# Two transformer layers on eight cores: fp32 scores in four 32-row bands, layer 1 by key tiles, one written-out timetable

**Trace summary.** The page is one execution under the profiler, slowest core; times in us unless marked ns, Lnnn a source line. Parts: engine busy times, 40 slices in busy tenths (PEclk is TensorE's granted clock), DMA queues, the critical chain, the costliest instruction groups (busy, mean ns, idle before and its releaser), DMA issues.

```text
span 239.6 us, 4263 instructions; the slowest of 8 cores (219.9 to 239.6 us)
## 1 busy us (share of the span) xinstructions
PE 203.8 (85%) x1553; PEld 145.0 (61%) x1553; DVE 130.2 (54%) x365; ACT 112.4 (47%) x210; POOL 95.4 (40%) x100
## 2 busy tenths in 40 slices
PE   6699805887989799999998999989777978997994
PEld 2453502465667587777796768876666544555483
DVE  3567923589868927565837366741423365542321
ACT  2223102377777745458657385850121117876041
POOL 2314970546795699036995086600110200000020
PEclk9979865588888868888888888888688999999999
DMA  5889999299999943345444220000000000000000
GB/s 120 230 255 303 250 211 218 57 270 381 359 324 324 361 131 99 97 158 132 135 125 142 55 79 1 3 0 0 0 3 0 0 0 3 0 3 1 0 3 22
DMA packets 15611, 29.07 MB, mean 121 GB/s; under 512 B 1888, under 2 KB 5600, under 8 KB 14944
## 3 DMA queue, kind: packets, MB, share of 16 engines
q1 hardware_dynamic: 15584, 28.73, 41.4%
HBM read 25.45 MB, written 0.13 MB: 107 GB/s over the span
## 4 chain that ended last, share of the span: by engine, by line
PE 63%; DVE 14%; issue 8%; ACT 5%; DMA 5%; POOL 2%; SPq 1%; DVEq 0%; POOLq 0%; ACTq 0%
PE psE L638 14%; PE psD L698 9%; PE psD L712 9%; PE psC L657 8%; PE psS L630 8%; DMA tiles<-in_bias 3%; PE psD L679 3%; DMA res<-in_x 2%; ACT prob L491 2%; PE psS L612 2%; PE psD L725 2%; DVE work L830 2%; DVE tiles L883 1%; PE psC L604 1%; ACT tiles L483 1%
## 5 line engine op out<-in xcount | busy, mean ns | idle before, releaser
L417 POOL TENSOR_TENSOR tiles<-tiles,mask_neg 128x512 f32<-128x512 f32 x64 | 75.4, 1205 | 27.7 <-DMA tiles<-in_bias 18.9
L491 ACT ACTIVATE prob<-psE 128x512 f32<-128x512 f32 x80 | 47.7, 596 | 44.7 <-PE psE L638 44.2
L875 DVE CUSTOM_DVE_ANT_0 tiles<-psS,tiles 128x512 f32<-128x512 f32 x64 | 43.7, 686 | 40.1 <-PE psS L630 32.6
L638 PE MATMUL psE<-ident,tiles 128*128 128x128 f32 x256 | 46.7, 315 | 5.8 <-DVE tiles L883 4.2
L638 PEld LDWEIGHTS psE<-ident,tiles 128*128 128x128 f32 x256 | 35.0, 159 | 17.3 <-issue 7.2
L483 ACT ACTIVATE tiles<-tiles,rmax 128x512 f32<-128x512 f32 x52 | 37.3, 719 | 15.4 <-DVE rmax L875 15.3
L432 POOL TENSOR_TENSOR rstd<-var_eps,neg_half 128x1 f32<-128x1 f32 x9 | 4.9, 549 | 96.2 <-DVE var_eps L898 96.2
L630 PE MATMUL psS<-qk 96*128 96x512 bf16 x64 | 29.0, 456 | 8.1 <-issue 5.7
L657 PE MATMUL psC<-prob,vx 128*32 128x128 f32 x640 | 24.5, 301 | 2.6 <-ACT prob L491 2.6
L657 PEld LDWEIGHTS psC<-prob,vx 128*32 128x32 f32 x640 | 18.5, 119 | 8.8 <-ACT prob L491 6.3
L698 PEld LDWEIGHTS psD<-hT,w 128*128 128x128 f32 x160 | 22.5, 222 | 1.8 <-issue 1.4
(11 more groups left out here) (108 smaller groups left out, 233.6 us busy)
## 6 DMA issues: line engine op xcount, KB each, us to landing
tiles<-in_bias SPq DMA_DIRECT2D x64, 256.0 KB, 4.7
w<-in_w SPq DMA_DIRECT2D x4, 1024.0 KB, 9.2
qk<-work SPq DMA_DIRECT2D x12, 256.0 KB, 7.6
rows<-in_rows SPq DMA_DIRECT2D x1, 1024.5 KB, 8.0
wqk<-in_wqk SPq DMA_DIRECT2D x2, 512.0 KB, 8.7
res<-in_x SPq DMA_DIRECT2D x1, 512.0 KB, 5.8
prob<-in_wada SPq DMA_DIRECT2D x1, 512.0 KB, 6.7
wv<-in_wv SPq DMA_DIRECT2D x2, 256.0 KB, 8.8
```

The lines of the kernel that those rows point to most:

```text
L417: pool.tensor_tensor(tiles[:, i % RING, :], tiles[:, i % RING, :], mask_neg[:, t, :], ALU.add).then_inc(masked, 1)
L491: act.activation(prob[:, g % PROBS, j, 0:w, :].rearrange("p k q -> p (k q)"), psE[:, n % 2, 0:w * P], ACT.Exp, scale=-1.0)\
L638: mm = pe.transpose(psE[:, n % 2, k * P:(k + 1) * P], tile[:, k * P:(k + 1) * P], ident[:, :])
L875: dve.tensor_tensor_reduce(tile, psS[:, n % 2, 0:plan.keys(n) * P], other, 1.0, -3e38, ALU.add, ALU.max, rmax[:, n:n + 1]).then_inc(s_drai ...
```

**Starting point.**

| | us |
|---|---|
| median of 3 runs | 232.17 (231.65 to 234.02) |
| profiled execution, longest span (core 7) | 239.6 |
| its die 0: median span of four cores | 223.3 |
| core 3, the longest span of die 0 | 224.7 |
| core 3: PE, DVE, ACT, POOL busy | 182.1, 132.3, 111.8, 97.0 |

**Computes.**

```python
# layer 0, per batch element: src 512x256, 16 heads of 16
emb = silu(sin_emb(timestep)) @ W_ada + b_ada          # scale, shift: 256 each
x = ln(src) * (1 + scale) + shift
scores = (x@Wq+bq)/4 @ (x@Wk+bk).T + attention_bias    # 16 x 512 x 512 of bias, fp32
probs = softmax(where(src_mask, -inf, scores))
x = x + (probs @ (x@Wv+bv)) @ Wo + bo
x = x + gelu2(ln(x)*g2 + beta2 @ W1 + b1) @ W2 + b2    # gelu2(v) = v*sigmoid(1.702 v), 1024 wide
# layer 1, causal, no bias
h = ln(x)*gamma1 + beta1
x1 = x + softmax(causal(h@Wq @ (h@Wk).T / 4)) @ (h@Wv) @ Wo + bo
x2 = x1 + gelu(ln(x1)*gamma2 + beta2 @ W1 + b1) @ W2 + b2
return x + gate * (x2 - x)
```

**Modification.** The whole program is written anew with the same division of work between the cores. What differs:

- **Scores of layer 0** are fp32 products over 32 rows: four heads lie in the four 32-row bands, and a quad's four matmuls write banks 0 to 3. The 32 rows of a band hold two heads of 16; `qT0` has one copy for each of the two with the other head's 16 rows zeroed. No bf16 parts and no rearranging DMAs are left. ScalarE's `sort_heads` orders the weight columns.
- **Layer 1** goes by pairs of query tile and key tile for all 16 heads (`scores16` to `gather16`) with a running maximum. A part's maxima are merged with the earlier ones, what was summed so far is scaled by `alpha` (`rescale16` on GpSimd), and the new part is added. The causal mask of a diagonal pair is added by four bf16 matmuls.
- **Odd cores** take the layer-0 tiles in the order 0, 3, 1, 2.
- **Banks** 4 to 7 serve all other products, by a written-out list.
- **Order**: every stage of both kinds of core has a number in a written-out `TIMETABLE`; engines still run their shares in order. `hold_warm` is gone; a warm-up of 22 matmuls at the start stays (before 18, 4 and 6).
- **Opening**: x comes in two halves, the first mask tile alone, four small loads go by ScalarE's queue. The Q projection is made per tile (`queries0`) rather than for all rows at once.
- The row forms of the condition are made by four transposes, not by two 512-column products.

```diff
-Q_ROLE = [0, 0, 1, 0, 2, 1]
-K_ROLE = [0, 1, 0, 2, 0, 1]
...
-WARM_UP = 18
+WARM_UP = 22
...
+TILES = [[0, 1, 2], [0, 3, 1, 2]]
+QUERIES = [list(range(SPLIT)), list(range(SPLIT, T))]
...
+TIMETABLE = [
...
+        'scores': '30 54 77 99 134 164 194 223 264 295 325 356 380 404 439 468',
...
+        'inner': '271 285 431 456 559 574 603 611 708 710',
...
+        'outer': '314 343 476 490 585 592 619 624 712 715',
...
+        'scores16': '539 580 623 662',
+        'reduce16': '542 547 552 555 586 588 591 594 625 626 627 636 666 669 672 674',
+        'merge16': '595 639 676',
...
+        'values16': '634 647 675 694',
...
+        'finish16': '698',
...
-                    pe.matmul(psS[:, n % 2, 0:w], q, k, start=True, stop=True).then_inc(s_filled, 1)
...
+                def scores(n):
+                    t, c2, side = plan.quads[n]
+                    pe.wait_ge(done["keep_queries0"], plan.nth["keep_queries0", t])
+                    pe.wait_ge(done["keep_keys0"], plan.nth["keep_keys0", c2])
+                    wait_scored("scores", n)
+                    slot = plan.tiles.index(t) % 2
+                    for j in range(G):
+                        band = slice(j * QW, (j + 1) * QW)
+                        mm = pe.matmul(psum[:, j, :], qT0[band, slot, side, c2, :], kT0[band, c2, :], start=True, stop=True)
+                    mm.then_inc(done["scores"], 1)
...
+                def scores16(t, k):
...
+                    if t == k:
+                        for j in range(G):
+                            pe.matmul(psum[:, j, :], ident_b[:, :], later[:, :, :].rearrange("p b n -> p (b n)"), start=True, stop=False)
+                    for b in range(G):
+                        c2, side = divmod(b, SIDES)
+                        for j in range(G):
+                            band = slice(j * QW, (j + 1) * QW)
+                            mm = pe.matmul(psum[:, j, b * P:(b + 1) * P], qT1[band, q, side, c2, :], kT1[band, c2, k * P:(k + 1) * P], start=t != k, stop=t != k or b == G - 1)
+                    mm.then_inc(done["scores16"], 1)
...
+                def reduce16(t, k, j):
...
+                    dve.tensor_reduce(dst, psum[:, j, :].rearrange("p (b n) -> p b n", b=G), AX_X, ALU.max).then_inc(done["reduce16"], 1)
...
+                def merge16(t, k):
...
+                    settle(dve.tensor_tensor(run_max[:, m, :], part_max[:, m, :], run_max[:, m - 1, :], ALU.max))
+                    finish(dve.tensor_tensor(part_max[:, m, :], run_max[:, m - 1, :], run_max[:, m, :], ALU.subtract), "merge16", t, k)
...
+                def sub16(t, k, j):
...
+                    dve.tensor_tensor(tile16[:, slot, j, :].rearrange("p (b n) -> p b n", b=G), psum[:, j, :].rearrange("p (b n) -> p b n", b=G),
+                                      run_max[:, m, j * G:(j + 1) * G].unsqueeze(2).to_broadcast([P, G, P]), ALU.subtract).then_inc(done["sub16"], 1)
...
+                def turn16(t, k, j):
...
+                    for b in range(G):
+                        mm = pe.transpose(bank[:, b * P:(b + 1) * P], tile16[:, slot, j, b * P:(b + 1) * P], ident[:, :])
+                    mm.then_inc(done["turn16"], 1)
...
+                def exp16(t, k, j):
...
+                    act.activation(prob[:, slot, j, :, :].rearrange("p b q -> p (b q)"), bank_of(plan, "turn16", t, k, j), ACT.Exp).then_inc(done["exp16"], 1)
...
+                def values16(t, k):
...
+                            mm = pe.matmul(bank[j * QW:(j + 1) * QW, b * P:(b + 1) * P], vx[1][:, k, v_at:v_at + QW],
+                                           prob[:, slot, 2 * high + low, SIDES * c2 + side, :], start=True, stop=True)
+                    mm.then_inc(done["values16"], 1)
...
+                def activate(u, h):
...
+                    if l:
+                        load_tables(TABLES_GELU)
...
-                def hold_warm(n, count):
-
-                    if n:
-                        pe.wait_ge(s_drained, n)
-                    for _ in range(count):
-                        pe.matmul(psS[:, 0, :], later[:, 0:P], later[:, :], start=True, stop=True)
```

More of the change, by code:

```diff
@@ L108, in __init__ @@
[L108 to L166, removed]
-                at(s + 25.3, "add_heads_bias", t)
-                at(s + 26.2, "keep_v", t)
-            else:
-                at(s + 19.9, "store", t)
@@ new lines, in __init__ @@
+        for stage in self.order:
+            seen[stage[0]] = seen.get(stage[0], 0) + 1
+            self.nth[stage] = seen[stage[0]]
+        at = {stage: i for i, stage in enumerate(self.order)}
+        self.users = {
+            "bank": {"keys0": [(0,), (1,)], "queries0": tiles, "values0": [(0,), (1,)], "condition_rows": [()], "turn": steps, "values": quads,
+                     "turn_context": quads, "turn_channels": units, "output": units, "turn_rows": self.norms, "inner": pieces, "outer": units,
+                     "keys1": tiles, "queries1": queries, "values1": tiles, "turn16": of_bands, "values16": parts, "turn_ctx16": parts},
+            "prob": {"values": quads, "values16": parts}, "tile16": {"part": parts}, "ctxd": {"unit": units}, "xn": {"norm": self.norms},
+            "hT2": {"unit": units}, "inner_u": {"piece": pieces}, "gT": {"piece": pieces}, "hT1": {"tile": tiles}, "raw16": {"part": parts},
+        }
@@ new lines, in two_layers, with first_use, freed @@
+        done = {name: sem(f"{name}_done") for name in sorted({stage[0] for plan in plans for stage in plan.order})}
+        N_MADE = 6
+        begun = set()
+        def first_use(eng, semaphore):
+            fresh = (eng, semaphore) not in begun
+            begun.add((eng, semaphore))
+            return fresh
+        def freed(plan, pool, *user):
+            last = plan.before[pool, user]
+            return [] if last is None else [(done[plan.freed(pool, last)[0]], plan.nth[plan.freed(pool, last)])]
@@ L454, in _ @@
+                run(plan, {f.__name__: f for f in (inv_x, inv_std, add_mask, modulate, after_norm, set_x1, rescale16)})
             branch(pool, part, program)
@@ L739, in _ @@
+                run(plan, {f.__name__: f for f in (ada_col, turn_x, keys0, queries0, values0, condition_rows, scores, turn, values, turn_context, turn_channels,
+                                                   output, turn_rows, inner, outer, keys1, queries1, values1, scores16, turn16, values16, turn_ctx16)})
             branch(pe, part, program)
```

1354 lines of the change are left out of this document (778 added, 576 removed), and 142 rows, old and new, of tables (PLACES, TIMETABLE).

**Outcome.** Run time went down by 9.1%.

The changed kernel takes 211.57 us (median of 4 runs, 209.3 to 214.4), the one before 232.27 in the same session (231.65 to 234.02). The ratio is 0.909, with a 95% interval of 0.903 to 0.916: about 21 us or 9% faster. The forecast was 212, in a range of 201 to 225. In some executions of every kernel one die shows a lower clock and the time is longer; medians and ranges here are of all executions, ratios and their intervals of the undisturbed ones alone.

The account below looks back on a forecast made before the run. TensorE (PE) was taken as the bound after the opening. Even cores summed 25 + 160 + 19.2 + 1 to 205, odd cores came to 205.4; plus 7.5 around the span gave 212.9, stated as 212, range 201 to 225.

Parts of the forecast that it names:

- From span to time: Whole kernel: what lies around the longest span stays at 7.5 us, so 205.4 becomes 212.9, stated as 212.
- the first turn at about 25: Opening: the first turned tile comes at about 25 us instead of 37.4, a gain of 12.5; bounds 22 and 29.
- A quad at 1.15, leaving it at 0.15: Layer-0 scores: four fp32 matmuls take 1.15 us plus 0.15 for leaving the group, 1.3 against 0.88 before.
- A part at 1.7: Layer-1 scores: 16 fp32 matmuls of 128 columns in four bands take 1.7 us, between 1.06 and 3.4.
- Even cores, 150.3 us of PE at 94%: Even cores, first turn to last attention: 150.3 us of TensorE work, 94% busy, takes 160 us; span 205.
- The bias tiles keep up: Bias-tile transfers: first 31 tiles with weights, some 16 MB, need 50 us, while the 31st turn comes at 68.
- Odd cores: Odd cores: layer-0 attention ends at 134 us, the serial last part takes 14.5, the whole sum is 205.4.
- The clock: Tail at half TensorE clock after the fillers go: costs 3 us on odd cores, 1 on even; bounds 0 and 9.
- Table loads: ScalarE's alternation of gelu and exponential: two more table loads in all, with ScalarE no bound.
- The first rival: Whole timetable: packs far better, PE 98% or more and a part at 1.06; time 199 to 205, chance 0.2.
- The second rival: Packing stays at 85 to 88%, with new waits for the banks; 220 to 230 us, chance 0.2 shared with the slow-tail case.
- the fourth: Tail: all its last 30 us run at 1.2 GHz, 9 us more, 219 to 222; chance 0.2 shared with the bank-wait case.

Follow-up runs that it names:

- the experiment: Against the changed kernel, SyncE issues the five layer-1 weight loads behind later bias tiles: 207.67 us, ratio 0.896 to the kernel before.

**Why the prediction was right, and where not.**

The time was right to 0.4 us. That closeness is luck: the forecast span after, 205.4, was 4.7 below the 210.1 measured, and what lies around a span was put 5.6 too high. With the 1.9 that was measured the same sum would have given 207.3. The price of the quads was right; the opening, the supply of bias tiles and the balance of the two kinds of core were not. One of the signs named for a wrong forecast did show: the even cores ended 6 to 11 us behind the odd ones.

**From span to time: wrong.** 232.17 less the 224.7 of the profiled execution's undisturbed die mixes two executions. Later runs of the kernel before have the spans of their own cores: 230.2 for 232.13, 231.1 for 232.97, 230.0 for 231.84. Each leaves 1.8 or 1.9 us. The longest core of such an execution is in most cases an odd one, at 228 to 233 us; core 3 at 224.7 was at the low end, some 5 us too low a start for the odd cores. Core 2 at 223.2 lay among the even ones, mostly 220 to 226, so the two kinds were not even to begin with.

**Opening, "the first turn at about 25": wrong,** outside its bounds of 22 and 29: 35.8 us on core 4, 32.6 on core 1. Even cores: the jump, 6.4 us on core 4 (the turned branch gave 28.3 to 29.5, at the upper bound), and V put ahead of the first turn, 2.83 us at the lower clock. The masks, which the sum let run beside K, came ahead of Q's write-out on VectorE, from 23.6 to 30.2 us on core 4; TensorE, done with Q and K at 28.8, idled 2.3 us for it. Odd cores: the chain of core 1 shows another cause,

```profile
11.11 12.23 DMA mask_u<-in_mask
23.36 0.70 DVE mask_row L1138
...
32.62 0.63 PE psum L883 x4
```

a mask transfer that lands at 23.4 us in a full queue and then holds VectorE, which also writes out Q. No experiment took the masks or this transfer away; their part was only read.

**A quad at 1.15, leaving it at 0.15: right.** 1.07 us for eight records, and transposes of 0.59 behind it against 0.44 elsewhere. Of the bounds 1.06, 1.49 and 3.4 it is the first: what a group costs over its columns is paid once. The Trainium skill's rule in the prediction (TensorEngine Tiling (Array Packing), Tiling Modes, Key Properties), drained once and then independent, agrees.

**A part at 1.7: too high.** Core 1:

```profile
154.40 1.10 PE psum L1022 x32
...
158.74 1.01 PE psum L1047 x32
```

1.10 for 32 records. The weight load of 128 columns for each product, for which I added 0.6, is hidden as the small ones of `values` are. Six parts make 3.6 us.

**Even cores, 150.3 us of PE at 94%: 142.5 in 152.8, 93%.** The share was right; the work was not. Of the 7.8 us less, 3.6 are for the parts, 1.0 for the quads and 1.7 for the half of V that went ahead of the turn (its full-clock length). But the 142.5 hold work at half clock. In the version with later weights and fillers, without the turned branch, the same stretch of core 4 (33.4 to 180.0 us) ran at a granted clock of 1.00, and PE was busy 137.6 of 146.6 us, some 1 us of fillers among them. So the forecast's work was too high by more than 7.8 us, and the rest of it stays unassigned; the added items alone come to 2.9 us, not the 2.5 written. The idle time was not where I put it: not spread, but 6.2 us up to 90 us, beside the waits for bias tiles.

**"The bias tiles keep up": wrong.** I divided 16 MB by the full rate from zero, and let the queue run through. But the ring of 12 was full from 27 to 36 us, since the first turn was late, and the layer-1 weights then stood between the tiles. Worth 3 to 4 us by the experiment. A late tile cost twice, as the granted clock was at 0.50 behind each of the two waits:

```profile
59.86 2.09 PE psum L874 x8
...
79.19 2.09 PE psum L874 x8
```

These quads took 2.09 us instead of 1.07. The chain's rows from 59.86 to 66.3 and from 79.19 to 82.3 us together are some 4 us longer than the same groups at full clock, an estimate from the rows of core 4; the forecast had 1 us for the clock on even cores, all told.

**Odd cores.** Layer-0 attention ended at 134.05, forecast 134, by two errors that cancel: the first turn came 7.6 us late, and the stretch took 101.4 instead of 109, with PE busy 95.3 us at 94% where the sum had 102.3 at 94%. From there to the last `scores16` it was 31.2 instead of 38.3 us, PE busy over 99% instead of 92% and the parts cheaper; from there to `output` 13.8, forecast 14.5; from `output` to the end 19.6, forecast 18.6 with the clock.

**The clock: 3 us on odd cores right, 1 on even too low,** 3 there too in the tail, beside what the half clock cost behind the bias tiles. Even cores have the same waits ahead of `output`.

**Table loads: the count was right.** Nine loads on an even core, where the kernel before has seven; taking seven away gave no gain that could be told from nothing, though some are in core 4's chain.

Even cores, added up: 205.2 + 10.6 for the start - 7.2 for PE's stretch + 1.5 for the tail (21.7 against 20.2) = 210.1. The opening lost what the cheap parts and quads had given. The first rival's packing did happen in part (PE at 99%, parts at 1.1), and with the opening, queue and clock mended the time is 202.8, inside its 199 to 205. The second rival's waits for banks were there, but small: quads waited 4.0 us on core 4 and 2.5 on core 1 for the quad before to be read out (`rmax`), on core 4 only behind the two late bias tiles. Besides, PE of core 4 idled 3.8 us in the third stage for layer-1 `prob` and `tile`. The whole tail at 1.2 GHz, the fourth, came true for some 10 us of it.

**What to carry to other kernels.**

When a rewrite moves a branch, ask what covers the jump into the second body, and start the sum for each kind of core at its own first instruction. A ring of buffers makes the supply depend on the first consumer: draw the queue's contents in order against the time at which each place comes free, and put nothing into it that isn't needed until much later. Where TensorE's clock falls behind a wait, count the wait and the slow work behind it. Take a span and its time from the same execution.

**What the runs showed of the hardware.**

- The jump to the second body of a branch left 7 to 9 us of "issue" in the chain wherever it stood: 2.95 to 12.11 us ahead of the opening (TensorE), 16.98 to 24.18 behind it (TensorE), 29.59 to 36.24 in the kernel before (VectorE). SyncE was not held like that: its first transfer behind the branch came at 8.0 us on core 4 and 7.4 on core 1.
- Four fp32 products over 32 rows and 512 columns took 1.07 us in four bands and 3.62 in one; sixteen of 128 columns with their own weights took 1.10.
- The same operation on VectorE, `mask_neg`, took 0.49 us on core 4 ahead of GpSimd's first `add_mask` at 25.29 us and 1.34 while GpSimd worked.
- Twenty-two warm-up matmuls at 12 to 20 us on core 4 did not keep the clock: PE was busy 1.7 of the 4 us from 28 to 32, the clock was granted at 0.84 from 30 to 32 and at 0.50 from 32 to 34, and the first quad, from 31.09, took 1.88 us.
